# Opening values and scores ahead of a DMA wait, and VectorE's small steps dealt out between the weighted products

## The edit

On TensorE, `values(0, j)` and `scores(1)` move in front of the waits for the DMA rows, and `natural(0)` and the exponents of batch 2 follow those of batch 1 at once; the loop then begins with batch 1. On ScalarE, `evacuate(0)` comes before `head_pairs(2, 4)`, and `square(0)` behind the first exponential of batch 1. On VectorE, the seven steps of `finish` are dealt out: steps 0 and 1 behind the first product of a batch, 2 and 3 behind the second, 4 and 5 behind the third, 6 behind the fourth.

```diff
@@ ScalarE
+            evacuate(0)
             head_pairs(2, 4)
-            for j in range(NJ):
+            exps(1, 0)
+            square(0)
+            for j in range(1, NJ):
                 exps(1, j)
             abs_sum(2)
             for b in range(B):
                 for j in range(NJ):
                     if b + 2 < B:
                         exps(b + 2, j)
-                    if j == NJ - 1:
+                    if j == NJ - 1 and b > 0:
                         evacuate(b)
-                square(b)
+                if b > 0:
+                    square(b)
@@ TensorE
+            pe.wait_ge(v_in, 16)
+            for j in range(NJ):
+                values(0, j)
+            scores(1)
             pe.wait_ge(ind_in, 16)
             pe.wait_ge(rows_in, 16 * 3 * (HG - 1))
             pe.wait_ge(soft_in, 16 * 3 * 2)
-            for n in range(NJ, 2 * NJ):
+            exponent(NJ)
+            natural(0)
+            for n in range(NJ + 1, 3 * NJ):
                 exponent(n)
-            pe.wait_ge(v_in, 16)
-            for b in range(B):
+            for b in range(1, B):
                 for j in range(NJ):
                     values(b, j)
@@ VectorE
-            def finish(head=-1, residual=-1, token=-1):
+            def finish(head=-1, residual=-1, token=-1, steps=range(7)):
 
-                for n in range(7):
+                for n in steps:
                     if head >= 0:
                         head_step(head, n)
...
             for b in range(B):
                 for j in range(NJ):
                     weighted(b, j)
-                finish(b - 1, b - 2, b - 3)
+                    finish(b - 1, b - 2, b - 3, range(2 * j, min(2 * j + 2, 7)))
                 if b == 1:
                     weight_scales()
```

## The computation

```python
# attention: q = layernorm(x), k = v = ctx
ig, fg = x_cat @ Wi + bi, x_cat @ Wf + bf
log_f_cum = cumsum(log_sigmoid(fg))
log_D = where(ltr, log_f_cum[s] - log_f_cum[t], -inf) + ig[t]
D = exp(log_D - max_log_D)
C = (q_h @ k_h.T / sqrt(16)) * D                 # the weighted product
Cn = C / (maximum(abs(C.sum(-1)), exp(-max_log_D)) + EPS)
h = Cn @ v_h
hn = (h - mean(h)) * rsqrt(var(h) + EPS) * ln_scale
x = x + hn
# feed-forward, on layernorm(x)
x = x + h_bitlinear(silu(bitlinear(n, w_gate)) * bitlinear(n, w_up), w_down)
# bitlinear: activations rounded to 8 bits per token (absmax), weights to -1, 0, 1
# h_bitlinear: the same behind a fast Walsh-Hadamard transform over 1024
```

## The kernel as it stood

| | before |
|---|---|
| median of 3 runs | 176.78 us (176.11 to 177.38) |
| the profiled execution | 176.48 us |
| its span | 174.7 us |
| mean granted TensorE clock | 0.909 |
| VectorE busy | 129.2 us (74%) |
| TensorE busy | 130.7 us (75%) |
| ScalarE busy | 104.4 us (60%) |
| GpSimd busy | 71.7 us (41%) |

### Profiler output for the unedited kernel

How to read it: one execution, slowest core, us unless ns; L and a number is a source line. 1 busy time by engine, 2 the same in 40 slices (tenths; PEclk the granted TensorE clock), 3 DMA queues, 4 the chain that set the end, 5 groups by cost and what they waited for, 6 DMA issues and landing times.

```text
span 174.7 us, 3324 instructions
## 1 busy us (share of the span) xinstructions
PE 130.7 (75%) x1161; PEld 79.5 (46%) x1161; DVE 129.2 (74%) x357; ACT 104.4 (60%) x153; POOL 71.7 (41%) x95
## 2 busy tenths in 40 slices
PE   7999993979998979773944695682396998667743
PEld 2477472234533525342521273640375775656631
DVE  6782833008499989989936999999979999996321
ACT  7305945687487686776176423753156887756780
POOL 7150340000717548375483672675044373452000
PEclk9999999699999999998585799879579999999995
DMA  5999970000000000000000000000000010000100
GB/s 131 418 411 398 268 81 14 0 0 6 2 0 4 0 0 4 2 4 0 2 0 0 0 0 0 0 6 0 30 0 0 32 33 0 30 32 0 34 30 30
DMA packets 3508, 8.74 MB, mean 50 GB/s; under 512 B 824, under 2 KB 2408, under 8 KB 2852
## 3 DMA queue, kind: packets, MB, share of 16 engines
q1 hardware_dynamic: 2724, 4.99, 8.8%
q10 hardware_dynamic: 576, 3.42, 5.8%
q0 software_dynamic: 192, 0.12, 0.5%
HBM read 6.89 MB, written 1.05 MB: 45 GB/s over the span
## 4 chain that ended last, share of the span: by engine, by line
DVE 37%; PE 24%; issue 12%; POOL 10%; ACT 8%; SPq 4%; DMA 2%; DVEq 0%; POOLq 0%; ACTq 0%
POOL small L521 7%; DVE cmat L296 5%; PE bank L561 5%; SPq L324 4%; PE pair L742 4%; DVE ftiny L997 4%; DVE qt L975 4%; DVE cmat L983 3%; PE bank L577 2%; DMA glhs<-parts 2%; PE pair L643 2%; DVE dt L296 2%; PE pair L764 2%; PE pair L622 2%; PE pair L665 2%
## 5 line engine op out<-in xcount | busy, mean ns | idle before, releaser
L868 DVE TENSOR_TENSOR cmat<-bank,dt 128x512 f32<-128x512 f32 x32 | 20.1, 684 | 16.4 <-PE bank L634 11.6
L722 PE MATMUL bank<-wq,xqt 128*128 128x512 bf16 x64 | 20.8, 447 | 7.8 <-ACT wf L434 4.8
L405 ACT ACTIVATE dt<-pair 128x512 f32<-128x512 f32 x32 | 18.4, 598 | 9.1 <-PE pair L625 5.8
L521 POOL TENSOR_TENSOR small<-small,mhalf 128x16 f32<-128x16 f32 x8 | 23.3, 2916 | 0.7
L296 POOL TENSOR_TENSOR cmat<-cmat 128x256 f32<-128x256 f32 x16 | 15.1, 963 | 20.5 <-DVE cmat L983 20.5
L742 PE MATMUL pair<-second,dt 128*128 128x128 f32 x128 | 18.2, 301 | 2.1 <-ACT dt L440 2.1
L518 POOL TENSOR_SCALAR small<-small 128x16 f32<-128x16 f32 x8 | 1.9, 235 | 40.4 <-DVE small L899 40.4
L742 PEld LDWEIGHTS pair<-second,dt 128*128 128x128 f32 x128 | 16.9, 213 | 2.8 <-ACT dt L447 2.2
L715 PE MATMUL pair<-first,dt 128*128 128x128 f32 x64 | 10.3, 285 | 10.3 <-DVE outb L1019 9.7
L622 PE MATMUL pair<-cmask,identb 128*128 128x512 bf16 x28 | 11.7, 416 | 7.8 <-ACT dt L405 4.7
L296 POOL TENSOR_TENSOR dt<-cmat 128x256 f32<-128x256 f32 x16 | 13.1, 841 | 9.5 <-PE pair L715 9.2
(11 more groups left out here) (126 smaller groups left out, 293.2 us busy)
## 6 DMA issues: line engine op xcount, KB each, us to landing
vaug<-ctx_in_dram SPq DMA_DIRECT2D x1, 1095.5 KB, 10.1
x<-x_in_dram SPq DMA_DIRECT2D x2, 512.0 KB, 5.7
ctxt<-ctxt_in_dram SPq DMA_DIRECT2D x1, 1024.0 KB, 8.3
wf<-wg_in_dram ACTq DMA_DIRECT2D x1, 1024.0 KB, 5.8
wf<-wu_in_dram ACTq DMA_DIRECT2D x1, 1024.0 KB, 9.9
wf<-wd_in_dram ACTq DMA_DIRECT2D x1, 1024.0 KB, 15.6
out_dram<-outb SPq DMA_DIRECT2D x8, 128.0 KB, 1.9
grhs<-indb SPq DMA_DIRECT2D x1, 384.0 KB
```

Source lines behind the costliest of these rows:

```text
L405: nc.scalar.activation(dt_[:, n % (2 * NJ), :], expo_bank[n % 2][:, :], ACT.Exp).then_inc(exp_ok, 1)
L521: nc.gpsimd.tensor_tensor(small[:, u, 6, :], small[:, u, 5, :], mhalf[:, :], ALU.pow).then_inc(hrs_ok, 1)
L722: last = nc.tensor.matmul((gate2, up2)[n][hf][:, :], xqt[:, b, c, :], wq[n][:, I * c + 512 * hf:I * c + 512 * hf + 512], start=(c == 0), s ...
L868: nc.vector.tensor_tensor(cmat[:, j, :], qk_bank[j][:, :], dt_[:, (NJ * b + j) % (2 * NJ), :], ALU.mult).then_inc(c_ok, 1)
```

## On the chip

Run time went up by 11.8%.

| | before | after |
|---|---|---|
| median of 4 runs each, same chip | 176.44 us | 196.74 us (195.87 to 197.93) |
| ratio after/before | | 1.118, 95% interval 1.113 to 1.124 |
| span of the profiled execution | 174.7 us | 194.0 us |
| mean granted TensorE clock | 0.909 | 0.856 |
| VectorE busy | 129.2 us (74%) | 128.8 us (66%) |

A forecast was written before the change was run, and what follows sets the result against it. Between 40 and 84 us VectorE and the serial score-bank hand-over were taken to set the pace. 176.8 + 11.6 (middle batches) + 5 (last batch) = 193.4, less a little for hidden waits: 193 us, range 186 to 197.

The forecast's parts named there:

- the distance from batch 2 to batch 7: Middle batches, first product to first product: 46.8 us against 35.2, so 11.6 us more.
- The hand-over of 2.2 us is exposed, and step 0 waits 1.2 us more: Between batches: score-bank hand-over exposed by about 1.8 us; behind the first product, step 0 waits 1.2 us more for hn.
- the 9.7 us forecast: One middle batch: 0.62 + 1.25 + 3.8 + 1.85 + 2.2 = 9.7 us, in place of 7.0 us.
- Batch 2, without token steps, takes about 8.7 us: Batch 2, which has no token steps, was to take about 8.7 us.
- In batch 7 the last product ends 7.5 us after the first starts: Last batch, on whose last product the feed-forward part waits: 7.5 us instead of 2.5, so 5 us more.
- The opening wins little, batch 2 starts within 1 us of its old 46.5: Kernel start: batch 1's products start near 34 instead of 39.7 us, but batch 2 within 1 us of 46.5.
- Dependent small steps lose their waits between the products: Rival on VectorE: waits vanish, hand-over overlaps, 5 us of earlier batch 1 carries through: 172 us; faster by over 1%: 0.06.

The follow-up runs named there:

- the spreading alone: Kernel before, with only VectorE's seven steps dealt out between the products and TensorE's and ScalarE's opening as before: 200.70 us, ratio 1.143.
- the opening alone: Changed kernel's TensorE and ScalarE order at the start, but all seven VectorE steps behind the fourth product as before: 173.56 us, ratio 0.986 to the kernel before.

## Looking back

### Why the prediction was wrong in size

The direction and the mechanism held. The sum was 16 us and the measured difference is 20.3 us; two terms were mis-sized. By the traces the distance from batch 2 to batch 7 grew by 16.6 us (forecast 11.6), the last batch's products by 5.8 us (forecast 5), and batch 2 started 3.2 us earlier (forecast nothing): 19.2 us. The second error hid part of the first. (The forecast's five batches add up to 46.9 us, not 46.8, and hn was ready 1.82 us after the product's start by its rows, not 1.85; neither matters.)

**The main cause.** Spreading VectorE's small steps between the products closes a loop through one batch. Between a batch's fourth product and the next batch's step 0 lie values, then the next scores on TensorE and beside them the last exponential and the copy of the values on ScalarE, then the move to natural layout and the copy to hn: 4.1 to 4.2 us at full clock and 5.0 to 5.7 us here, in which VectorE has only its last step and one product to do; then come steps 0 to 5 with three products, 5.4 us, and only then the next fourth product. A batch takes 10.4 us in place of 7.0 us. Before, the seven steps (4.2 us) stood behind the fourth product and hid the scores, and four products (2.5 us) stood in front of step 0 and hid the copy to hn. With the spreading alone the kernel took 200.7 us, with the opening alone 173.6 us, against 175.8 us. Of the 23 us between the opening alone and the whole change, 15 us are this loop at full clock and 8 us the lower clock that comes with it (next paragraph).

**"The hand-over of 2.2 us is exposed, and step 0 waits 1.2 us more": right at full clock, too short here.** This is the step that failed. The 2.2 us were read where TensorE ran at full clock. In the changed kernel TensorE waits for products, and its clock falls. The idle time of TensorE in front of exponents and values (engine, line, waited for: us in total, times, longest), before from 44 to 82 us, and in front of values after from 43 to 95 us:

```profile
PE pair L622 <- ACT dt L405: 3.5, 4, 1.1
...
PE pair L643 <- DVE cmat L868: 0.2, 1, 0.2
```

```profile
PE pair L647 <- DVE cmat L877: 17.0, 11, 2.8
```

With 17.0 us of waits for products, up to 2.8 us each, in place of 0.2 us (and 3.5 us for ScalarE, never over 1.1 us), the granted clock of batches 3 to 5 is 0.84 in place of 1.00: the half level of 1.2 GHz for part of each batch, and the full one of 2.4 GHz for the rest. The half level covers the hand-over: the scores take 1.2 to 2.1 us in place of 1.15, the values 0.65 in place of 0.43, and from product to product it is 3.1 to 3.9 us in place of 2.2 in the batches that also build an exponent there. With matmuls that fill the idle time the clock stays at 1.00, the hand-over is 2.2 us and a batch 9.5 to 9.7 us, which is the 9.7 us forecast; from batch 2 to batch 7 it is 46.4 us (forecast 46.8), and the kernel takes 188.9 us. So the clock is worth 7.8 us of the 20.3 us by the medians, and 6.3 us by the two traces between batch 2's first product and the last product; the forecast held none of it. The Trainium skill ("TensorE: Matmul & The Clock Gate", the part "A second HAM failure mode: psum-queue depth-cycling") tells of a kernel (bf16, 512 columns) in which frequent short idles of TensorE between groups of matmuls made its clock swing between the two levels. By that rule a kernel that puts short waits in front of every group of values loses clock even though none is long; the trace agrees, with 11 waits of which the longest is 2.8 us and a granted clock of 0.67 to 0.84 in each batch from 2 to 6.

**"Batch 2, without token steps, takes about 8.7 us": it took 10.3 us.** The same cause: its hand-over was 3.9 us, and the granted clock of the batch 0.67. With the added matmuls, at full clock, the batch took 8.6 us.

**"In batch 7 the last product ends 7.5 us after the first starts": 8.3 us**, since at half clock the move to natural layout took 1.98 us in place of 1.1, and step 0 waited 2.2 us. With the added matmuls, at full clock, it was 7.3 us.

**"The opening wins little, batch 2 starts within 1 us of its old 46.5": it started at 43.3 us.** The second mis-sized term, on the other side. The forecast let ScalarE do the same work ahead of the scores of batch 2. But batch 0's copies moved out of that stretch: its values were copied at 29.0 us, before the rows came at 30.2 us, and its square and hn copy ran between the exponentials of batch 1. The scores of batch 1 ran at 28.9 us, so batch 1's products started at 31.5 us, not 34. From the end of ScalarE's absolute sum to the last exponential of batch 3 it is 6.2 us in place of 8.9 us, since the copies of batch 0, with an idle of 1.2 us for natural, no longer stand there. In traces of kernels with this opening batch 2 starts between 43.3 and 46.1 us; by the runs the opening alone saves 2.3 us.

**Two waits or one.** The forecast added the hand-over and the wait for hn as two costs. The sum came out at full clock, but they are two looks at one chain: taking the first away does not shorten it. With the added matmuls and the next batch's scores formed in two halves, the first half already behind the second product, the first wait went from 1.8 us to nothing and the second grew from 1.4 to 3.2 us; the kernel took 189.4 to 198.5 us, no less. ScalarE's copy of the values, for which the move to natural layout also waits, ended 2.1 to 2.2 us behind the fourth product with either order. With the added matmuls and the steps of the batches b-2, b-3 and b-4 between the products, in place of b-1, b-2 and b-3, hn was there in time and the kernel took 186.8 us in place of 188.9 us. There TensorE, with the added matmuls, was busy for 8.7 of 8.8 us of a batch, so that run does not show what the later steps would bring without them; nor was natural tried ahead of the scores.

**"Dependent small steps lose their waits between the products"**, the way to 172 us, did not happen: steps 0 to 5 and three products take 5.4 us, while their sum by the rows of before is 3.8 + 1.8 = 5.6 us. There was almost nothing to hide. With two steps behind the second product and five behind the fourth the kernel took 183.5 us, and its one batch at full clock 7.5 us.

### What to carry to other kernels

Before work of an engine is moved from one block into gaps, ask what the block was hiding, on both sides of it: here a bank hand-over ran under the block, and the block's input became ready under what stood ahead of it. When the answer closes a loop (product, other engines, small steps, product), the period is the loop's length, and taking one of its parallel waits away brings nothing. And price what TensorE will do at the clock that it will have: if the change makes it wait in every round, take the half-clock durations from the trace where the clock is half, as long as no trace shows that it stays full.

### What the runs showed of the hardware

- The clock fell though no wait of TensorE for a product was longer than 2.8 us and TensorE was busy for 7.1 of 10.4 us in a batch (granted 0.84). With matmuls added in front of the waits, TensorE busy for 8.7 of 9.5 us, it stayed at 1.00, and the added work made the kernel 7.8 us faster (188.9 against 196.7 us).
- The scores of four groups, 16 matmuls of 32 rows each in the profile, take 1.15 us; those of two groups, 8 matmuls, take 1.13 us. Splitting them costs the full time twice. The Trainium skill ("TensorE: Matmul & The Clock Gate", the part "Why this matters for your kernels") says that matmuls on distinct groups of 32 rows run at the same time; the traces agree: twice as many took 0.02 us more.
